# AdaLN-conditioned FFN with LoRA experts: row sums of W taken by ScalarE from a second copy of W, and the bias of the first two tiles added in the output buffer

## The diff under test

The 48 matmuls of `row_sums` go. In their place:

- The 72 sums of gate and A: DVE adds the 8 chunks of `w_raw` into `g_part` (one `tensor_reduce`), and PE multiplies ones in plain fp32 with it, one matmul of 72 columns, where `row_sums(0)` stood. ACT copies the result to `w_sum`.
- The 1024 sums of W_base: SP loads W_base a second time, in natural layout, as 8 blocks of 128 rows of 512 KB (`w_nat`, four buffers). ACT sums each block's rows with the accumulator of a copy (`row_sum`), POOL spreads a block's 128 sums on a diagonal (`diagonal`), and PE multiplies ones in fp32 with four diagonals at a time: two matmuls of 512 columns. The first stands after `transpose_lora(1)`, the second in the step of tile 2. ACT copies them out (`sum_copy`).
- Since these sums come later, tiles 0 and 1 are put into `out_sb` without bias, and DVE adds it there (`late_bias`, twice) in the step of tile 2. SP stores both tiles only then.

```diff
+            for n in range(NAT):
+                load_wn(n)
             for t in range(2):
                 sp.wait_ge(x01_lo_ready, 2 * (t + 1))
                 load_xt(t + 2, t)
...
+            for n in range(NAT, KC):
+                sp.wait_ge(r_step, n - NAT + 1)
+                load_wn(n)
...
-            step(0, 1, load_t=False)
-            step(1, 0, load_t=False)
+            step(0, 1, load_t=False, keep=True)
+            step(1, 0, load_t=False, keep=True)
+            for t in range(2):
+                sp.wait_ge(late_biased, t + 1)
+                sp.dma_start(out_t[t], out_sb[:, t, :]).then_inc(out_stored[t], 16)
             step(1, 1)
...
+            def diagonal(n):
+                pool.wait_ge(r_step, n + 1)
+                nc.gpsimd.tensor_scalar(r_diag[:, n, :], ident[:, :], r_col[:, n:n + 1], None,
+                                        ALU.mult).then_inc(diag_step, 1)
+            pool.wait_ge(consts, 8)
+            for n in range(4):
+                diagonal(n)
+            x_low(2, 0)
+            for n in range(4, KC):
+                diagonal(n)
+            x_low(3, 1)
...
+            def row_sum(n):
+                act.wait_ge(wn_loaded[n % NAT], 16 * (n // NAT + 1))
+                nc.scalar.activation(w_nat[:, n % NAT, :], w_nat[:, n % NAT, :], ACT.Copy,
+                                     accum_out=r_col[:, n:n + 1]).then_inc(r_step, 1)
...
             z_high(0, 2, first=True)
+            row_sum(0)
+            row_sum(1)
             act.wait_ge(lora_t_mm, 1)
             nc.scalar.activation(lora_t[:, :], t_ps[:, 0:P], ACT.Copy).then_inc(lora_t_ready, 1)
-            sum_copy(1)
             x_high(1, 0)
             block_high(1, 1, first=True)
             z_high(1, 0)
+            row_sum(2)
+            row_sum(3)
+            row_sum(4)
             z_high(1, 1)
+            row_sum(5)
             ratio_exp(1)
-            sum_copy(2)
+            row_sum(6)
+            row_sum(7)
+            step(1, 0, sums=True)
+            sum_copy(1)
+            step(1, 1)
...
+                if early:
+                    z_low(t, 1)
+                    gating(t)
+                    dve.wait_ge(sum_ready, 2)
+                    late_bias(0)
+                    dve.wait_ge(evacuated, 2 * G)
+                    late_bias(1)
+                    x_bias(j, parity)
...
+            nc.vector.tensor_reduce(g_part[:, :],
+                                    w_raw[:, 0:KC * WIDTH[0]].rearrange("p (k c) -> p c k", k=KC)[:, 0:GZ, :],
+                                    AX.X, ALU.add).then_inc(g_part_ready, 1)
             w_low(PER_G)
...
-            row_sums(0)
+            pe.wait_ge(ones32_ready, 1)
+            pe.wait_ge(g_part_ready, 1)
+            nc.tensor.matmul(s_ps[:, GS:GS + GZ], ones_32[:, :], g_part[:, :], start=True, stop=True).then_inc(g_sum_mm, 1)
...
+            def row_sums(h):
+                if h > 0:
+                    pe.wait_ge(sum_ready, h)
+                pe.wait_ge(diag_step, 4 * (h + 1))
+                nc.tensor.matmul(s_ps[:, :], ones_32[:, :],
+                                 r_diag[:, 4 * h:4 * (h + 1), :].rearrange("p n c -> p (n c)"),
+                                 start=True, stop=True).then_inc(sum_mm, 1)
...
                 z_group(t, parity, 2)
+                if sums:
+                    row_sums(1)
                 o_group(t, parity, 1)
```

More of the change, by code:

```diff
@@ L45 @@
 AGG_BANK = 2
+GS = 160
+NAT = 4
 G = 3
@@ L68, with build @@
 PER_G = KC // PC
-def build(nc, x, xt, wext, bt, small, out):
+def build(nc, x, xt, wext, wn, bt, small, out):
     x_t = x.rearrange("b c h -> (b c) h").rearrange("(t p) h -> t p h", p=P)
@@ L87, in build @@
         w_lo = sb("w_lo", [P, KC * NCOL], F32R)
+        w_nat = sb("w_nat", [P, NAT, D])
+        r_col = sb("r_col", [P, KC])
+        r_diag = sb("r_diag", [P, KC, P])
+        g_part = sb("g_part", [P, GZ])
         w_sum = sb("w_sum", [P, NCOL])
@@ L163, in build @@
         w_lo_ready = sem("w_lo_ready")
+        g_part_ready = sem("g_part_ready")
+        g_sum_mm = sem("g_sum_mm")
+        g_sum_ready = sem("g_sum_ready")
+        late_biased = sem("late_biased")
+        wn_loaded = [sem(f"wn_loaded{n}") for n in range(NAT)]
+        r_step = sem("r_step")
+        diag_step = sem("diag_step")
         sum_mm = sem("sum_mm")
@@ L228, in _, with load_wn @@
             load_xn(1, 1)
+            def load_wn(n):
+                sp.dma_start(w_nat[:, n % NAT, :], wn[n * P:(n + 1) * P, :]).then_inc(wn_loaded[n % NAT], 16)
+            for n in range(NAT):
+                load_wn(n)
             for t in range(2):
@@ L233, in _, with step @@
                 load_xt(t + 2, t)
-            def step(j, parity, load_t=True, load=True):
+            for n in range(NAT, KC):
+                sp.wait_ge(r_step, n - NAT + 1)
+                load_wn(n)
+            def step(j, parity, load_t=True, load=True, keep=False):
                 t = 2 * j + parity
@@ L324, in block_high, with sum_copy, step @@
                                          ACT.Copy).then_inc(blk_hi_ready, 1)
[L326 to L330, removed]
+            def row_sum(n):
+                act.wait_ge(wn_loaded[n % NAT], 16 * (n // NAT + 1))
+                nc.scalar.activation(w_nat[:, n % NAT, :], w_nat[:, n % NAT, :], ACT.Copy,
+                                     accum_out=r_col[:, n:n + 1]).then_inc(r_step, 1)
+            def sum_copy(h):
+                act.wait_ge(sum_mm, h + 1)
+                cols = x_half(h)
+                nc.scalar.activation(w_sum[:, GZ + cols.start:GZ + cols.stop], s_ps[:, :],
+                                     ACT.Copy).then_inc(sum_ready, 1)
+            def step(j, parity, last=False, sums=False):
                 t = 2 * j + parity
@@ L382, in _ @@
                     z_high(0, 1, first=True)
-            sum_copy(0)
+            act.wait_ge(g_sum_mm, 1)
+            nc.scalar.activation(w_sum[:, 0:GZ], s_ps[:, GS:GS + GZ], ACT.Copy).then_inc(g_sum_ready, 1)
             x_high(0, 1, first=True)
@@ L485, in gating, with add_out @@
                                         ALU.subtract).then_inc(gate_step, 1)
-            def add_out(j, parity, first=False, groups=range(G)):
+            def add_out(j, parity, first=False, groups=range(G), early=False):
                 t = 2 * j + parity
-                dve.wait_ge(x_biased, t + G)
+                if early:
+                    dve.wait_ge(xn_loaded[parity], 16)
+                else:
+                    dve.wait_ge(x_biased, t - 1)
                 if not first:
@@ L497, in add_out, with late_bias @@
                                             x_nat[:, parity, cols], ALU.add).then_inc(evacuated, 1)
+            def late_bias(t):
+                nc.vector.scalar_tensor_tensor(out_sb[:, t, :], w_sum[:, GZ:NCOL], bias[:, t:t + 1], out_sb[:, t, :],
+                                               ALU.mult, ALU.add).then_inc(late_biased, 1)
             def step(j, parity, early=False, last=False):
@@ L501, in step @@
                 z_low(t - 1, 2)
-                x_bias(j, parity)
+                if not early:
+                    x_bias(j, parity)
                 z_low(t, 0)
                 block_low(t, parity)
-                add_out(j - 1 + parity, 1 - parity, first=early)
-                if last:
+                add_out(j - 1 + parity, 1 - parity, first=early, early=early)
+                if early:
+                    z_low(t, 1)
[4 more added lines that the diff above has]
+                    late_bias(1)
+                    x_bias(j, parity)
+                elif last:
                     gating(t)
@@ L588, in _ @@
             z_low(1, 0)
+            dve.wait_ge(xn_loaded[0], 16)
             first_tile_out(0)
@@ L593, in _ @@
             first_tile_out(2)
-            x_bias(0, 1)
             step(1, 0, early=True)
@@ L662, in transpose_lora, with step @@
                                  start=True, stop=True).then_inc(lora_t_mm, 1)
-            def step(j, parity):
+            def row_sums(h):
[5 more added lines that the diff above has]
+                                 start=True, stop=True).then_inc(sum_mm, 1)
+            def step(j, parity, sums=False):
                 t = 2 * j + parity
@@ L755, in _ @@
             o_group(1, 1, 0)
-            z_group(1, 1, 2, chunks=range(KC // 2))
-            row_sums(2)
-            z_group(1, 1, 2, chunks=range(KC // 2, KC), bank_free=True)
+            z_group(1, 1, 2)
             o_group(1, 1, 1)
             transpose_lora(1)
-            with pe.Fori(1, PAIRS - 1) as j:
+            pe.wait_ge(g_sum_ready, 1)
+            row_sums(0)
+            step(1, 0, sums=True)
+            step(1, 1)
+            with pe.Fori(2, PAIRS - 1) as j:
                 step(j, 0)
```

19 lines of the change are left out of this document (10 added, 9 removed).

## The computation

```python
# conditioner: a 64x64 matrix per batch from 8 kernels, and a bias per (batch, channel)
att = softmax(mlp(cond_128))                      # (32, 8)
agg_w = einsum('bk,koi->boi', att, weight)        # (32, 64, 64)
agg_b = att @ bias_k                              # (32, 64)
y = einsum('boi,bih->boh', agg_w, x) + agg_b[:, :, None]
# feed-forward with top-2 LoRA experts, on y as (2048, 1024)
out = y @ W_base.T + moe_lora(y, gate_W, A, B)
return x + out
```

## Baseline

| What | us |
|---|---|
| Median of 3 runs | 260.84 (260.07 to 262.17) |
| The profiled execution, whole | 262.14 |
| Its span, first to last instruction | 260.4 |
| PE busy in the span | 255.2 (98%) |
| DVE busy | 126.6 (49%) |
| ACT busy | 67.9 (26%) |
| POOL busy | 39.1 (15%) |

### Profiler output for the unedited kernel

One profiled execution on the slowest core, in us unless ns is written; L12 is line 12 of the kernel. 1 busy time (PEld: TensorE's weight loads), 2 busy tenths in 40 slices (PEclk: granted clock), 3 DMA queues, 4 the chain that ended last, 5 costly groups with the idle time before them and its releaser, 6 DMA issues.

```text
span 260.4 us, 4329 instructions
## 1 busy us (share of the span) xinstructions
PE 255.2 (98%) x1493; PEld 251.2 (96%) x1493; DVE 126.6 (49%) x398; ACT 67.9 (26%) x153; POOL 39.1 (15%) x31
## 2 busy tenths in 40 slices
PE   8899999999999999999999999999999999999994
PEld 5699999999999999999999999999999999999993
DVE  2858718554543553644543453634543453634542
ACT  4547431311313131311313121311313121312110
POOL 3000012030404021030404021030404030030000
PEclk9999999999999999999999999999999999999998
DMA  6999200227060422406060422406060512403022
GB/s 189 404 395 296 86 0 4 74 88 244 0 241 1 145 96 75 168 0 242 0 241 1 156 86 87 155 6 235 0 242 0 168 74 88 154 38 125 0 83 81
DMA packets 9528, 31.04 MB, mean 119 GB/s; under 512 B 1072, under 2 KB 1584, under 8 KB 9520
## 3 DMA queue, kind: packets, MB, share of 16 engines
q1 hardware_dynamic: 9520, 30.93, 34.3%
HBM read 22.54 MB, written 8.39 MB: 119 GB/s over the span
## 4 chain that ended last, share of the span: by engine, by line
PE 95%; DMA 2%; DVE 1%; SPq 1%; ACT 0%; issue 0%; DVEq 0%
PE z_ps L625 26%; PE z_ps L626 25%; PE z_ps L627 25%; PE o_ps L644 3%; PE o_ps L641 3%; PE o_ps L639 3%; PE o_ps L655 3%; PE o_ps L653 3%; DMA w_raw<-wext_in 2%; PE s_ps L682 2%; PE s_ps L683 2%; PE o_ps L733 1%; PE t_ps L661 0%; DVE w_lo L420 0%; SPq L218 0%; ACT w_hi L308 0%
## 5 line engine op out<-in xcount | busy, mean ns | idle before, releaser
L625 PE MATMUL z_ps<-w_hi,xt_hi 128*128 128x366 f32 (+1 forms) x384 | 129.4, 337 | 0.7 <-DVE w_lo L420 0.6
L626 PE MATMUL z_ps<-w_lo,xt_hi 128*128 128x366 f32 (+1 forms) x384 | 128.3, 334 | 0.0
L627 PE MATMUL z_ps<-w_hi,xt_lo 128*128 128x366 f32 (+1 forms) x384 | 127.8, 333 | 0.0
L625 PEld LDWEIGHTS z_ps<-w_hi,xt_hi 128*128 128x128 f32 x384 | 73.4, 191 | 1.7 <-issue 1.1
L626 PEld LDWEIGHTS z_ps<-w_lo,xt_hi 128*128 128x128 f32 x384 | 73.6, 192 | 0.0
L627 PEld LDWEIGHTS z_ps<-w_hi,xt_lo 128*128 128x128 f32 x384 | 73.5, 191 | 0.0
L425 DVE TENSOR_TENSOR z_lo<-z_ps,z_hi 128x366 fp32r<-128x366 f32 (+1 forms) x48 | 25.8, 537 | 94.3 <-ACT z_hi L314 94.3
L289 POOL TENSOR_TENSOR xt_lo<-xt_raw,xt_hi 128x1024 fp32r<-128x1024 f32 x14 | 36.9, 2633 | 190.1 <-ACT xt_hi L304 190.1
L314 ACT ACTIVATE z_hi<-z_ps 128x366 fp32r<-128x366 f32 (+1 forms) x48 | 22.9, 476 | 145.9 <-PE z_ps L627 145.9
L441 DVE SCALAR_TENSOR_TENSOR x_nat<-w_sum,bias,x_nat 128x1024 f32<-128x1024 f32 (+2 forms) x18 | 20.8, 1158 | 4.8 <-DMA x_nat<-x_in 2.8
L496 DVE TENSOR_TENSOR out_sb<-o_ps,x_nat 128x366 f32<-128x366 f32 (+1 forms) x44 | 19.9, 506 | 4.7 <-PE o_ps L655 3.8
(11 more groups left out here) (89 smaller groups left out, 159.8 us busy)
## 6 DMA issues: line engine op xcount, KB each, us to landing
x_nat<-x_in SPq DMA_DIRECT2D x16, 512.0 KB, 4.7
xt_raw<-xt_in SPq DMA_DIRECT2D x15, 512.0 KB, 5.4
out<-out_sb SPq DMA_DIRECT2D x15, 512.0 KB, 3.0
w_raw<-wext_in SPq DMA_DIRECT2D x8, 366.0 KB, 9.0
w_raw<-wext_in SPq DMA_DIRECT2D x4, 364.0 KB, 5.6
par<-small_in SPq DMA_DIRECT2D x1, 576.0 KB, 7.2
xt_raw<-xt_in SPq DMA_DIRECT2D x2, 256.0 KB, 3.8
out_sb<-bt_in SPq DMA_DIRECT2D x2, 256.0 KB, 12.9
```

The lines of the kernel that those rows point to most:

```text
L625: nc.tensor.matmul(dst, hi, w_cols(w_hi, g, k), start=(k == 0), stop=False)
L626: nc.tensor.matmul(dst, hi, w_cols(w_lo, g, k), start=False, stop=False)
L627: last = nc.tensor.matmul(dst, lo, w_cols(w_hi, g, k), start=False, stop=(k == KC - 1))
```

## Measured

Run time went down by 0.9%.

The changed kernel takes 258.44 us (median of 12 runs, 257.63 to 260.61), the kernel before 261.37 us (12 runs on the same chip, 259.96 to 262.17). By the medians the gain is 2.9 us. The ratio on record is 0.991, which is that of the means (258.90 and 261.24): a gain of 2.3 us, with an interval of 0.988 to 0.994, 1.6 to 3.1 us. The forecast was 257.4 us, a gain of 3.4 on a median before of 260.84 from 3 runs; half of the 1.0 us by which it missed the median lies in that median of before. The profiled execution of the changed kernel took 258.37 us with a span of 256.7, 3.7 us less than the span before.

The account below looks back on a forecast made before the run. PE's own list of matmuls, busy 255.2 of 260.4 us, was taken to bound the kernel. The terms -8.06 + 0.25 + 1.92 + 0.1 + 2.4 = -3.4 us gave 257.4 us, range 255.2 to 259.5.

Parts of the forecast that it names:

- Removal: The 48 row-sum matmuls on PE, 0.168 us each, cover no wait; taking them out is worth 8.06 us.
- The fp32 matmuls: Two 512-column matmuls added to PE, scaled from the 128-column passes at L733: 1.92 us for both.
- The matmul of 72 columns: Added to PE for the gate and A sums; at most two passes of 128 columns, 0.25 us.
- First tiles: Tiles 0 and 1: the new ACT row sums and loads are covered; counted 0.1 us, upper end 0.7.
- rival 3: First tiles late too: lora_t costs 0.7 us, tile 1's gating 0.6; gain 2.1, time 258.7 us; chance 0.12.
- 2.5 us to spare: At o_group(1, 1, 0): tile 2's load lands at about 33 us, its inputs take 2.1, the group comes at 37.7.
- The wait: PE waits 2.4 us (1.3 to 3.7) before o_group(3, 1, 0): tile 4's load late, then POOL blocks blk_lo.
- That is just covered: In the step of tiles 2 and 3, z_low(2, 2) is done at 63.7 us, when PE wants it.
- rival 1: At tile 3, blk_lo runs beside POOL without blocking; PE waits 1.0 us, time 256.0 us; chance 0.12.
- rival 2: The whole gain of 5.9 us shows, needing tile 4's load at 64.5 or earlier; 255.0 us; chance 0.10.
- The later loads stand as they did, so nothing is late again.: Behind the wait at o_group(3, 1, 0), PE stays 3.4 us ahead of the old schedule; no further loss.
- Rival 4: Slower: PE falls to the low clock in its wait at o_group(3, 1, 0), losing 2.3 to 7.5 us; chance 0.06.

Follow-up runs that it names:

- e9: The changed kernel profiled once more with no edit; 258.22 us.
- e8: The changed kernel profiled once more with no edit; 260.92 us.
- e11: The changed kernel profiled once more with no edit; 260.59 us.

## Afterwards

### Why the prediction was right

- *Removal.* -8.06 us was right: 7.0 for the 42 of 48 matmuls that the old kernel was run without.
- *The fp32 matmuls.* The two sums took 0.91 us (at 42.04) and 0.87 us in the chain, against 0.96 each: the scaling from the passes at L733 was 5 to 10% high. The matmul of 72 columns took 0.17 us, below the bound of 0.25.
- *First tiles.* They cost nothing in the profiled execution, as forecast. But the cover depends on when PE goes fast. In e9 it was gone: 0.95 us were lost at tile 1's transpose, one of the two places that rival 3 named, and 0.38 at `o_group(1, 1, 0)`, for which the prediction had 2.5 us to spare; together as much as that rival had for its two (0.7 + 0.6). The forecast took the start of the one execution it had, a late one, as given.
- *The wait.* The path was right link by link. The load went out at 61.41 with 4.45 us to landing (forecast 62.5 on a start 0.89 later, and 4.4); `blk_lo` ran 1.93 us behind POOL, and PE waited 2.26 us, 2.13 to 2.40 in the other four (forecast 2.4). The stretch to the transpose of tile 3 grew by more than the listed wait, by 2.68 us. Of the rest, 0.24 stand in the first matmul behind the wait (0.41 in the chain, where the others step by 0.17), and some 0.15 ahead of it, where the third matmul of `o_group(2, 0, 2)` had to wait for `z_low(2, 2)`: "That is just covered" was short by this much, and the 0.15 stay in the kernels without the wait (14.79 us instead of 14.64). Both kernels that free `blk_lo` or the copy took the wait away, so rival 1 (no blocking, a wait of 1.0) and rival 2 (no wait) are out. The prediction gave rival 1 a chance because the trace held only one meeting of DVE and POOL. It held twelve more, in which POOL was the one held (2.64 to 2.72 us, from 66.72 us on), so 0.12 was too much.
- *"The later loads stand as they did, so nothing is late again."* Right, but the steps behind are 14.64 us instead of 14.61, which from the transpose of tile 3 to that of tile 14 makes 0.37 us, and the tail is longer by another 0.2. These 0.6 us I had at nothing. They are what is missing between 3.4 and 2.8, since the other differences of the table cancel. They belong to the program and not to one execution: the steps are 14.64 us in all eleven profiled executions of the changed kernel and its variants, and 14.60 or 14.61 in both of the old kernel. Their cause stays open.
- *Rival 4.* I gave the fall of the clock 0.06 and wrote that nothing in the trace shows one. It came in two of the five profiled executions, so its chance was far too small. Its price, 1.4 us, was below the smallest that I worked out (2.3, from the low stretch at the start), and the two executions stayed below those of the kernel before on the same chip (260.92 against 261.77, 260.59 against 262.56). The Trainium skill, "TensorE: Matmul & The Clock Gate", section "Part 1: The HAM clock gate", says that idleness sends the engine back to the half clock. These runs agree, with falls behind waits of 2.02 to 2.18 us in three executions, but 2.14 to 2.40 us left the engine at full clock in three others.

The timed runs besides these have no traces, but each has its mean granted clock. Of the 12 runs of the changed kernel, the two slowest (260.50 and 260.61) have 0.993, the figure of e8 and e11. The others have 1.00, or 0.986 and 0.987 like the profile above, whose low stretch lay at the start (0.50 from 8.2 to 14.9 us). A mean doesn't say where in a run the low stretch lay, so this points to falls in these two without showing them; the median of 258.44 would then hold none, and the mean some 0.2 us.

### What to carry to other kernels

Work taken off the bounding engine is paid out only up to the next thing that comes late, so look for the transfer that the change puts behind something new, and follow it through what stands behind its consumer on each engine. A GpSimd subtraction with SBUF operands should be placed like a lock: put the short two-input VectorE operations ahead of it, and moving a load earlier may only move the collision. A wait on TensorE costs its length, and in some executions a stretch at half clock behind it.

### What the runs showed of the hardware that I had not expected

- PE's granted clock fell to the lower level for some 3 to 4 us behind single waits of 2.02, 2.13 and 2.18 us (0.50 to 0.54 in windows of about 3 us), and stayed at 1.00 behind 2.14, 2.26 and 2.40 us. Behind a wait of 7.15 us PE stepped at 0.30 us for 5.5 us.
- A wait lengthened PE's stretch by more than its listed idle time: 2.50, 2.36 and 2.61 us over the 14.79 of the kernels without it, for listed waits of 2.26, 2.14 and 2.40 us, 0.2 us more. The first matmul behind it took 0.41 us in the chain, where the others step by 0.17.
- POOL is held too: its subtraction took 3.20 us instead of 2.40 when it started while DVE was still in `late_bias`, and 2.64 to 2.72 when it started in `x_bias`.
- Two plain fp32 matmuls of 512 columns took 0.87 and 0.91 us each; the row sum of 1024 columns on ACT ran at a pace of 1.04 us with its accumulator read of 0.19 us almost hidden.
